# Reading the relation rows of two blocks per superblock on TensorE instead of gathering them, in the first 18 superblocks

**Profile.** The page is one execution under the profiler, slowest core; times in us unless marked ns, Lnnn a source line. Parts: engine busy times, 40 slices in busy tenths (PEclk is TensorE's granted clock), DMA queues, the critical chain, the costliest instruction groups (busy, mean ns, idle before and its releaser), DMA issues.

```text
span 1944.0 us, 35237 instructions
## 1 busy us (share of the span) xinstructions
PE 1861.5 (96%) x13045; PEld 1691.1 (87%) x13046; DVE 791.0 (41%) x1834; ACT 1005.8 (52%) x2286; POOL 1390.9 (72%) x1410
## 2 busy tenths in 40 slices
PE   6848988999999999999999999999999999999998
PEld 5838877989999999998998998999998998998887
DVE  8953332334344334343343343333343343333332
ACT  6444644555555555555555555555554554553445
POOL 4877777777777777777777777777777777777600
PEclk9968988999999999999999999999999999999999
DMA  8185444434434434444444443443443443444300
GB/s 245 52 288 183 125 113 119 127 104 125 123 104 128 124 104 126 126 108 122 126 113 117 126 124 106 126 125 103 128 125 102 128 124 104 127 111 111 91 12 6
DMA packets 91761, 232.32 MB, mean 120 GB/s; under 512 B 24748, under 2 KB 39210, under 8 KB 91679
## 3 DMA queue, kind: packets, MB, share of 16 engines
q0 software_dynamic: 66336, 184.06, 35.6%
q1 hardware_dynamic: 24528, 46.21, 7.3%
q10 hardware_dynamic: 815, 1.16, 0.2%
HBM read 217.90 MB, written 13.44 MB: 119 GB/s over the span
## 4 chain that ended last, share of the span: by engine, by line
PE 86%; POOL 6%; DVE 3%; issue 3%; DMA 1%; ACT 1%; DVEq 0%; SPq 0%
PE z L757 34%; PE agg L802 17%; PE y L781 17%; PE pr L811 9%; POOL H L405 3%; PE y L733 3%; POOL R L405 2%; PE y L722 2%; DVE H L941 2%; PE y L677 2%; PE z L707 1%; PE y L745 1%; ACT big L508 1%; PE y L788 1%; PE y L725 1%
## 5 line engine op out<-in xcount | busy, mean ns | idle before, releaser
L405 POOL DMA_INDIRECT H<-h_table,src x784 | 764.8, 976 | 238.9 <-issue 237.1
L405 POOL DMA_INDIRECT R<-r_table,typ x598 | 613.3, 1026 | 199.0 <-issue 197.8
L593 ACT ACTIVATE h<-z,bns 128x256 f32<-128x256 f32 (+1 forms) x864 | 417.3, 539 | 617.6 <-PE z L757 615.1
L1140 DVE SCALAR_TENSOR_TENSOR acc<-y,wg,acc 128x256 f32<-128x256 f32 x392 | 173.4, 479 | 805.0 <-PE y L781 805.0
L802 PE MATMUL agg<-S,H 128*86 128x64 f32 x4704 | 399.6, 243 | 0.7 <-issue 0.7
L802 PEld LDWEIGHTS agg<-S,H 128*86 128x86 f32 x4704 | 395.0, 160 | 2.2 <-issue 1.2
L757 PE MATMUL z<-hT,big 128*128 128x256 f32 (+1 forms) x1728 | 386.2, 367 | 2.2 <-ACT h L593 2.2
L781 PE MATMUL y<-big,h 128*128 128x256 f32 x1568 | 375.5, 380 | 2.6 <-DVE lg L1109 1.6
L757 PE MATMUL z<-h,big 128*128 128x256 f32 (+1 forms) x1728 | 375.5, 360 | 0.4
L757 PEld LDWEIGHTS z<-h,big 128*128 128x128 f32 x1728 | 304.9, 190 | 36.9 <-ACT h L593 1.0
L781 PEld LDWEIGHTS y<-big,h 128*128 128x128 f32 x1568 | 293.2, 190 | 40.7 <-issue 3.0
(11 more groups left out here) (162 smaller groups left out, 1060.7 us busy)
## 6 DMA issues: line engine op xcount, KB each, us to landing
H<-h_table,src POOLq DMA_INDIRECT x784, 2.8
tb<-in_typ_row SPq DMA_DIRECT2D x24, 448.0 KB
R<-r_table,typ POOLq DMA_INDIRECT x598, 2.8
h_table<-big SPq DMA_DIRECT2D x7, 910.0 KB, 8.6
big<-in_x SPq DMA_DIRECT2D x7, 896.0 KB, 10.9
big<-in_w SPq DMA_DIRECT2D x8, 768.0 KB, 4.7
acc<-in_x SPq DMA_DIRECT2D x22, 256.0 KB, 5.4
out<-acc SPq DMA_DIRECT2D x22, 256.0 KB
```

What stands on the lines that cost most here:

```text
L405: pool.indirect_dma_start(out=to[:, b * DX:(b + 1) * DX], out_offset=None, in_=tab, in_offset=bass.IndirectOffsetOnAxis(ap=ix[:, J * SB + ...
L593: last = s_.activation(o[:, m, 0:wide_], z_[:, m, 0:wide_], ACT.Relu, bias=bns[:, l, 1, c:c + 1], scale=bns[:, l, 0, c:c + 1])
L1140: last = v.scalar_tensor_tensor(out=acc[:, g % 3, t, :], in0=b[:, t * D:(t + 1) * D], scalar=wg[:, t, e_:e_ + 1], in1=acc[:, g % 3, t, :], ...
```

**Old kernel.**

| what | before |
|---|---|
| time, median of 3 runs | 1946.18 us (1945.04 to 1946.32) |
| the profiled execution | 1947.07 us, span 1944.0 us |
| PE busy | 1861.5 us (96%) |
| POOL busy | 1390.9 us (72%), 784 gathers of `H` and 598 of `R` |
| ACT busy | 1005.8 us (52%) |
| DVE busy | 791.0 us (41%) |
| one-hots: `OH<-tb,iota_t`, four for a read | 744 of 393 ns |
| one-hots: `OH<-OH`, one for a read | 186 of 631 ns |

**Computes.**

```python
h_src = layernorm(x)[src]                       # gather: one row of 256 per edge
r_uv = relation_emb[edge_type]                  # gather: one row of 256 per edge
m = clifford_linear(h_src * r_uv, msg_w, msg_b)
m = m * sigmoid(r_uv @ gate_w.T + gate_b) * norm(deg_src, deg_dst)
h_agg = segment_sum(m, dst)
x = x + clifford_linear(layernorm(x) + h_agg, upd_w, upd_b)
w = softmax(mean(layernorm(x)) @ Wr + br)       # router over 8 experts
x = x + sum_e w[e] * expert_e(layernorm(x))     # three 256x256 layers each
```

**Change tried.** In the first 18 superblocks (`FILL`), relations of two blocks are read on TensorE and those of two are gathered. The first read of a superblock stands, as before, ahead of the sums of the superblock before it; the second stands behind those sums and waits until VectorE has taken the first out of `PR`. The reads are numbered through (`q`), and the one-hots and the loads of types go by that number. `R` still has 45 places; they now hold the first 21 superblocks instead of the first 15, so the 45 gathers ahead of `H(0)` stay 45, and 18 gathers of `R` in all fall away. At the start the one-hots of superblock 1 are made after the first tile of x was normalised and turned.

```diff
+def read_blocks(j, fill, whole):
+    if j >= whole:
+        return []
+    return [(2 * j, SB - 2), (2 * j + 1, SB - 1)] if j < fill else [(fill + j, SB - 1)]
-def ring(nsb, whole):
+def ring(nsb, fill, whole):
...
-        k = SB if j >= whole else GB
+        k = SB - len(read_blocks(j, fill, whole))
...
+    FILL = min(END[2], WHOLE) if LOOP else 0
+    PLACE = ring(NSB, FILL, WHOLE)
+    NR = RB // (GB - 1) - 1
...
                 def types_act(J):
-                    if J >= WHOLE:
-                        return
-                    c = J // TC
-                    act.wait_ge(tb_ld[c % 3], 32 * (c // 3 + 1))
-                    if J > 1:
-                        act.wait_ge(rel_full, J - 1)
...
+                    for q, b in read_blocks(J, FILL, WHOLE):
+                        c = q // TC
+                        act.wait_ge(tb_ld[c % 3], 32 * (c // 3 + 1))
+                        if q > 1:
+                            act.wait_ge(rel_full, q - 1)
...
                     types_act(0)
-                    types_act(1)
                     norm_act(0)
                     hx_act(0)
+                    types_act(1)
...
                     pe.wait_ge(prod, J + 1)
-                    if not isinstance(J, int) or J + 1 < WHOLE:
-                        rel_pe(J + 1, j + 1)
+                    read = read_blocks(j + 1, FILL, WHOLE if isinstance(J, int) else NSB)
+                    for q, b in read[:1]:
+                        rel_pe(J - j, q)
                     for b in range(SB):
...
                     last.then_inc(mm, 1)
+                    if len(read) > 1:
+                        second_pe(j + 1)
...
+                def second_pe(j):
+                    for q, b in read_blocks(j, FILL, WHOLE)[1:]:
+                        pe.wait_ge(pr_taken, j + 1)
+                        rel_pe(0, q)
...
                     last = v.tensor_tensor(H[:, J % NH, 0:cut], H[:, J % NH, 0:cut], rows(J), ALU.mult)
-                    if J >= WHOLE:
-                        last.then_inc(prod, 1)
-                        return
-                    dve.wait_ge(rel_full, J + 1)
-                    v.tensor_tensor(H[:, J % NH, cut:cut + 258], H[:, J % NH, cut:cut + 258], PR[:, 0:258], ALU.mult).then_inc(prod, 1)
+                    read = read_blocks(J, FILL, WHOLE)
+                    for q, b in read:
+                        dve.wait_ge(rel_full, q + 1)
+                        h_ = H[:, J % NH, b * DX:b * DX + 258]
+                        last = v.tensor_tensor(h_, h_, PR[:, 0:258], ALU.mult)
+                        if (q, b) != read[-1]:
+                            last.then_inc(pr_taken, 1)
+                    last.then_inc(prod, 1)
```

More of the change, by code:

```diff
@@ L73, in build @@
     NT, NSB, GROUPS, END, STEP, LOOP, WHOLE = sizes(n, e)
-    PLACE = ring(NSB, WHOLE)
-    NR = RB // GB
+    FILL = min(END[2], WHOLE) if LOOP else 0
+    PLACE = ring(NSB, FILL, WHOLE)
+    NR = RB // (GB - 1) - 1
+    NQ = FILL + WHOLE
     NG = len(GROUPS)
@@ L92, in build @@
     burst = min(END[1], NSB - 1) if NG > 1 else 0
-    NTC = -(-WHOLE // TC)
+    NTC = -(-NQ // TC)
     RT_PARTS = ((0, RT // 16 * 16), (RT // 16 * 16, RT))
@@ L236, in build @@
         tb_ld = [sem(f"types_loaded{i}") for i in range(3)]
-        oh_t, rel_full, rh_done, rl_done = (sem(x) for x in ("type_onehots", "relations_read", "r_high", "r_low"))
+        oh_t, rel_full, pr_taken, rh_done, rl_done = (sem(x) for x in ("type_onehots", "relations_read", "relations_taken", "r_high", "r_low"))
         iotas, consts, pool_own, dloc_done, z_row = (sem(x) for x in
@@ L339, in _ @@
                     sp.dma_start(wts[:, i, :, :, :].rearrange("p j k d -> p (j k d)"), a["w"][i, :, :]).then_inc(ld_w[i], 16)
-                stored = 0
+                stored, chunks = 0, min(3, NTC)
                 for g, (t0, w) in enumerate(GROUPS):
+                    ahead = (END[g + 1] + END[g + 2] + 1) // 2 + 3 if g + 2 < NG else NSB
+                    for c in range(chunks, NTC):
+                        if TC * c < FILL + min(ahead, WHOLE):
+                            sp.wait_ge(oh_t, TC * (c - 2))
+                            load_types(c)
+                            chunks += 1
                     sp.wait_ge(out_ready, g + 1)
@@ L352, in _ @@
                         stored += 16
-                    if g + 3 < NTC:
-                        sp.wait_ge(oh_t, min(TC * (g + 1), WHOLE))
-                        load_types(g + 3)
                     if g + 3 < NG:
@@ L361, in _ @@
                     sp.wait_ge(tb_ld[i], 32 * len(range(i, NTC, 3)))
-                assert NG + 3 >= NTC
             @block.gpsimd
@@ L527, in types_act @@
                 def types_act(J):
-                    if J >= WHOLE:
-                        return
-                    c = J // TC
-                    act.wait_ge(tb_ld[c % 3], 32 * (c // 3 + 1))
-                    if J > 1:
-                        act.wait_ge(rel_full, J - 1)
[L535 to L540, removed]
+                    for q, b in read_blocks(J, FILL, WHOLE):
[3 more added lines that the diff above has]
+                            act.wait_ge(rel_full, q - 1)
+                        at_ = (q % TC) * P
+                        for k in range(4):
+                            last = s_.activation(OH[:, q % 2, k, :], tb[:, c % 3, at_:at_ + P], ACT.Abs, bias=iota_t[:, k:k + 1])
+                        last.then_inc(oh_far, 1)
+                        act.wait_ge(oh_far, q + 1)
+                        s_.activation(OH[:, q % 2, :, :], OH[:, q % 2, :, :].bitcast(fp32), ACT.Relu, scale=-1.0, bias=1.0).then_inc(oh_t, 1)
                 def copy(o, i_):
@@ L654, in general @@
                     norm_act, hx_act, x2_act, ht_act, soft_act, ffn = program(Ring(ZS))
-                    act.sem_inc(oh_t, WHOLE)
+                    act.sem_inc(oh_t, NQ)
                     for g in range(NG):
@@ L804, in sb_pe, with rel_pe @@
                     last.then_inc(mm, 1)
-                def rel_pe(J, j):
-                    pe.wait_ge(oh_t, J + 1)
+                    if len(read) > 1:
+                        second_pe(j + 1)
+                def rel_pe(more, q):
+                    pe.wait_ge(oh_t, more + (q + 1))
                     for k in range(4):
                         for x in (RH, RL):
-                            last = pe.matmul(PR[:, 0:258], OH[:, j % 2, k, :], x[:, k, 0:258],
+                            last = pe.matmul(PR[:, 0:258], OH[:, q % 2, k, :], x[:, k, 0:258],
                                              start=k == 0 and x is RH, stop=k == 3 and x is RL)
                     last.then_inc(rel_full, 1)
+                def second_pe(j):
+                    for q, b in read_blocks(j, FILL, WHOLE)[1:]:
+                        pe.wait_ge(pr_taken, j + 1)
+                        rel_pe(0, q)
                 def ready(pe):
@@ L850, in fast @@
                     ready(pe)
-                    rel_pe(0, 0)
+                    for q, b in read_blocks(0, FILL, WHOLE)[:1]:
+                        rel_pe(0, q)
                     tiles = [w for t0, w in GROUPS] + [0, 0]
@@ L855, in fast @@
                     ux_pe(0, tiles[0])
+                    second_pe(0)
                     for J in range(END[0]):
@@ L1250, in layout @@
     n, e, nrel = x.shape[0], src.shape[0], L0_gnn_relation_emb.shape[0]
-    nt, nsb, *_ = sizes(n, e)
+    nt, nsb, _, ends, _, loop, whole = sizes(n, e)
     nb = nsb * SB
@@ L1271, in layout @@
     bn = np.stack([np.stack([g[k + str(l)].reshape(NE * 2, P).T for k in ("b", "g", "be", "m", "v")], 1) for l in (1, 2)], 1)
-    row = np.full((-(-nsb // TC) * TC, SB, P), nrel, np.asarray(edge_type_500).dtype)
+    fill = min(ends[2], whole) if loop else 0
+    row = np.full((nsb * SB, P), nrel, np.asarray(edge_type_500).dtype)
     row.reshape(-1)[:e] = np.asarray(edge_type_500)
+    read = [SB * j + b for j in range(nsb) for q, b in read_blocks(j, fill, whole)]
+    row = np.concatenate([row[read], row[:-len(read) % TC]])
     return {
-        "typ_row": np.ascontiguousarray(row[:, SB - 1, :]).reshape(-1, TC * P),
+        "typ_row": np.ascontiguousarray(row).reshape(-1, TC * P),
         "x": xp, "src": cols(src, n), "typ": cols(edge_type_500, nrel), "dst": cols(dst, dst[-1]),
```

**After the run.** New time over old: 1.0043, so close to no change.

The changed kernel took 1954.56 us in the median of 8 runs (1949.44 to 1957.82), the kernel before 1945.40 us (8 runs, 1944.90 to 1946.32): a ratio of 1.0043 (95% interval 1.0032 to 1.0054), so slower by 9.2 us in the medians and some 8 us by the ratio, where no change was forecast. The profiled execution took 1954.61 us with a span of 1952.8 us, against a span of 1944.0 us: 8.8 us more.

The account below looks back on a forecast made before the run. GpSimd's gathers bound TensorE until about 298 us, then TensorE is busy to the end. Matmuls 18, less 18 of waits and 5 of clock, plus 5 of ScalarE waits: nothing, put at +0.8 us; 1947 us, 1941 to 1953 us.

Parts of the forecast that it names:

- the gathers taken away bring nothing: GpSimd, superblocks 0 to 17: 18 gathers, some 24 us, fall almost wholly behind 298 us, where TensorE no longer waits.
- TensorE's last wait: TensorE's wait for products ended by H(22): 5.07 us, ending at 297.93 us; its release was to stay there.
- 18 us of added matmuls fit in: TensorE: 18 more reads, about 1 us each, set against 20.4 us of waits for products.
- the waits for ScalarE cost a few us: TensorE, steps of the experts: ScalarE waits for the second read, causing TensorE short waits; 5 us in the sum.
- 18 us of waits for products: TensorE until about 298 us: 18 us taken off, from 20.4 us of waits, about 2 us ahead of the first sums.
- 5 us of clock: TensorE: higher clock if it idles less, up to 8 us possible, 5 us taken off in the sum.
- the low clock at 245 to 265 and 285 to 305 us: TensorE's clock of 0.66 and 0.78 in these stretches: up to 8 us come back if it idles less.
- The named way to the slower side: Superblocks 9 to 13: reads and waits carry about 7 us past 298 us, 1953 us; slower by over 0.2%: 0.25.

**Why the prediction was wrong.**

The forecast was 1947 us, 1941 to 1953 us, and no change; the kernel took 1954.56 us against 1945.40 us (ratio 1.0043).

**The main cause.** TensorE reads relation rows with matmuls of one-hots, and waits in order cost it more than idle time and clock gave back. ScalarE makes these one-hots into two buffers, in one queue with the activations of the experts' layers. With two reads per superblock, the second set of one-hots needs the buffer that the second read of the superblock before still uses, and that read stands behind the sums. So again and again (28 times, 40.4 us in all) ScalarE stands until TensorE is through with it, then works 1.9 us on one-hots, while TensorE has gone on with the experts and waits for an activation that stands behind them in the queue. TensorE waited 11.2 us for ScalarE at 163 to 269 us, against 0.5 us for the same superblocks before. With a third buffer of one-hots, all added matmuls and one-hots kept, these waits fell to 2.6 us and the kernel took 1944.75 us, against 1945.45 us for the kernel before and 1954.28 us for the same kernel with two buffers, where these waits were 12.2 us. TensorE's idle time from 125 us to the end of the sums of superblock 15 went from 14.9 us before to 25.0 us, and with the third buffer back to 15.0 us.

**That the gathers taken away bring nothing: right.** The prediction held that hardly any of the 18 gathers lies ahead of the `H` gather that ends TensorE's last wait. With them taken away and nothing in their place the kernel took 1944.22 us (ratio 0.9994, 0.9984 to 1.0004), and TensorE's waits for products (source rows times relation rows, which VectorE makes when GpSimd's gathers have landed) stayed at 20.6 us. GpSimd did stand once for 3.96 us in the changed kernel, for places of the ring of relation rows that TensorE's lateness kept taken, but TensorE came to the sums of superblock 22 15 us after the last gather for them (311.88 against 296.91 us).

**That 18 us of added matmuls fit in: right, but by the clock as much as by the waits.** With each of the reads of superblocks 0 to 17 made twice and nothing else changed, the kernel took 1946.05 us (ratio 1.0006, 0.9996 to 1.0015). The waits for products fell by 10.3 us there, not by 18 us, and the last of them stayed at 5.00 us; TensorE's busy time to the sums of superblock 23 rose by 7.5 us only, so by this estimate some 10 us came back by the clock (0.91 in place of 0.84), where the prediction had 5 us. TensorE was late by 5.5 us at most and was back in step by superblock 18. With the wait added until VectorE has taken the first read's rows, but no second one-hots, it was 10.8 us late at most and the kernel took 1945.89 us.

**That the waits for ScalarE cost a few us and the sum is nothing: wrong. This is the step that failed.** The prediction added 18 us of matmuls, took off 18 us of waits for products and 5 us of clock, and put the new waits for ScalarE at 5 us. It saw that ScalarE would wait for the second read inside a step of the experts, but had only its busy share, 14.06 of 20 us, and 2.2 us of work per read to price that with. In the profiled executions, from 125 us to the sums of superblock 23, busy time rose by 13.2 us, which is 18 less 5 as forecast; idle time fell by 4.4 us in place of 13 us. Two terms were off: the waits for ScalarE, the start left out, grew by 10.5 us in place of 5 us (from 1.4 to 11.9 us), and the waits for products shrank by 12.5 us in place of 18 us (from 20.4 to 7.9 us), since 7.5 of the 20.4 us lay ahead of 238 us and as much stayed there (7.4 us up to 269 us). A busy share does not price an engine that works in order: what counts is what stands behind the wait in its queue. The matmuls alone made TensorE 5.5 us late, the waits with nearly no added matmuls 17.3 us, both together 30.8 us. The stretch from superblock 15 to 23 pays back some 22 us (30.8 less 8.8): 14.4 us of idle time, 12.9 us of it waits for products that GpSimd held up, and 7.6 us of busy time, at a granted clock of 1.00 where it was 0.83. Each part alone fitted in; together 8.8 us were left and were carried through 172 more superblocks to the end, since TensorE is full there.

**The clock: it came back late, and was lost elsewhere first.** The prediction took the low clock at 245 to 265 and 285 to 305 us (0.66 and 0.78) as a gain, and these did rise to 0.96 and 1.00. But idle pieces of 0.98, 2.14 and 1.93 us at 164 to 178 us (1.0, 1.2 and 0.6 us with three buffers) go with a granted clock of 0.68, between its two levels of 1.2 and 2.4 GHz, over 31.5 us; with three buffers the same work ran at 1.00, though the stretch ahead of it ran at 0.83 there and at 1.00 in the changed kernel. From 125 us to the sums of superblock 23, the changed kernel took 193.85 us with 168.37 us busy, the one with three buffers 181.63 us with 162.41 us busy, both with the same matmuls. So of the 12.2 us between them 6.0 us are slower matmuls and 6.3 us idle time. Against the two-buffer kernel that differs from the one with three by the buffer alone (193.12 us with 166.45 us busy) it is 4.0 us of matmuls and 7.5 us of idle time. The profiled execution with three buffers was the fastest of its ten, 2.4 us under their median. At 165 to 185 us the clock was 0.57 in the changed kernel, 0.67 in the one with types loaded for 7 reads at a time and 0.66 with the second read cut to one matmul; in the five others, the kernel before among them, where ScalarE does not wait for that second read, it was 0.87 to 1.00. The low clock was not tried apart from these waits, nor was another order of ScalarE's work with two buffers.

**The named way to the slower side was near.** It said that added reads and waits for ScalarE and for `PR` (the one place into which reads go) add up to more than the later waits swallow, 1953 us. Slower by over 0.2% got a chance of 0.25; the mechanism is what happened, with the larger part in the wait for ScalarE, and it began earlier than the stretch named (205 to 225 us): TensorE was 12.3 us late by 192.6 us.

The Trainium skill, "Perfetto Trace Analysis", section "Optimization Strategy", says that a gap which keeps repeating on the engine that should be saturated can point to too few buffers for the next tile. That agrees in part: waits of up to 2.1 us for ScalarE repeated on TensorE, and one more buffer removed 9.6 of 12.2 us of them. But the buffer that lacked was not one of TensorE's next tile: it held up another job in ScalarE's queue.

**What to carry to other kernels.**

When an engine is given a second, interleaved job with a small ring of buffers, find for each wait what it waits for and what stands behind it in the same queue; if independent work that another engine needs stands there, try one more buffer before you cut the work. Here the buffer alone (1944.75 us) gave as much as leaving the second set out (1945.89 us). Work moved into idle time fits only as long as the sum of work, new waits and lower clock stays under that idle time: lay both traces side by side by a repeating unit and see where the lateness peaks and how much of it is paid back. Before taking work off an engine that runs without a pause, find which of its items end the other engine's waits; those behind the last such wait bring nothing.

**What the runs showed that was not expected.**

The changed kernel's runs spread over 8.4 us (1949.44 to 1957.82 us), those of the kernel before taken with them over 1.4 us. The kernel with types of 7 reads ran from 1953.78 to 1957.67 us in 4 runs; in the 31 runs beside the experiments, though, the kernel before spread over 4.7 us itself. The mean granted clock of the span went with it in the changed kernel's runs: 0.988 in the run of 1949.44 us, 0.982 in that of 1957.82 us. A likely reading, not tested apart, is that in the kernel before the waits for GpSimd at up to 298 us swallow what the clock does ahead of them, and that in the changed kernel, where TensorE no longer waits there, it shows in the time.

In the changed kernel TensorE was never more than 2.3 us idle at a time behind 140 us, and still ran at a granted clock of 0.57 at 165 to 185 us, against 0.87 before:

```profile
165.00:185.00 20.00, 15.88 (x85) 14.99 (x86) 6.47 (x24) 10.72 (x25) 15.43 (x16) 0.57 0.66 197
```
